# A dispatch kernel: eight early blocks numbered from two batches, the last batch's chain first on each engine, and a ring of 11 block pairs

## The diff under test

- `NEARLY` falls from 16 to 8: four pairs are numbered early, from the counts of batches 0 and 1; the other sixteen late. The early loads wait for the sends of two batches instead of three, the late ones for those of batches 2 and 3.
- The ring of block pairs has 11 buffers instead of 7, four of them in `pt[0]`.
- Of the eight shared steps six come first, one stands after the four early pairs, one at the end.
- The sync queue reads the table entries of the early pairs, and of the first two late pairs, before it waits for the sends.
- On PE, ScalarE, VectorE and GpSimd the routing of batch 2 moves into the last attention tiles, and residual, normalisation, routing and rank of batch 3 move up by one or two steps. Ties and score splitting of batch 2 move from GpSimd to VectorE; GpSimd sends batch 1 before it copies batch 2.
- The rows of `zs` are numbered by partition first, so that each partition's results of a batch are contiguous when read back.

```diff
-RING = 7
+RING = 11
+XRING = 7
-NEARLY = 16
+NEARLY = 8
 NES = NEARLY // 2
 FRONT = 6
-SEQ = [("shared", s) for s in range(FRONT)] + [("pair", s) for s in range(NSB)] + [("shared", s) for s in range(FRONT, NSH)]
+LATE_AHEAD = 2
+SEQ = [("shared", s) for s in range(FRONT)] + [("pair", s) for s in range(NES)] + [("shared", FRONT)] \
+    + [("pair", s) for s in range(NES, NSB)] + [("shared", s) for s in range(FRONT + 1, NSH)]
...
-        xblk = [x_all[:, k * 2 * ROW:(k + 1) * 2 * ROW] for k in range(RING)]
+        xblk = [x_all[:, k * 2 * ROW:(k + 1) * 2 * ROW] for k in range(XRING)] \
+            + [pt[0][:, k * 2 * ROW:(k + 1) * 2 * ROW] for k in range(RING - XRING)]
...
+        def counts_ps(k):
+            return ps_lg[:, 2 * BANK + QUART:2 * BANK + QUART + E] if k == 0 else ps_x[:, 2 * NT * E:2 * NT * E + E]
...  (sync)
             sp.wait_ge(tab_ready, 1)
-            sp.wait_ge(sent, 16 * 2 * NT * (B - 1))
-            for s in range(RING):
-                load_pair(s)
+            early = [fetch(s) for s in range(NES)]
+            sp.wait_ge(sent, 16 * 2 * NT * 2)
+            for s in range(NES):
+                load_pair(s, *early[s])
...
-            for s in range(RING, NES):
-                load_pair(s)
             sp.wait_ge(tab_ready, 2)
+            late = [fetch(s) for s in range(NES, NES + LATE_AHEAD)]
             sp.wait_ge(dead_in, 16)
             sp.wait_ge(fill_in, 16 * E)
-            sp.wait_ge(sent_last, 16 * 2 * NT)
+            sp.wait_ge(sent_last, 16 * 2 * NT * 2)
             for s in range(NES, NSB):
-                load_pair(s)
+                load_pair(s, *(late[s - NES] if s < NES + LATE_AHEAD else fetch(s)))
...
+            results = zs[0:2 * B * S, :].rearrange("(p i s) d -> p i s d", p=P, s=2)
             for b in range(B):
-                sp.dma_start(zl[b], zs[2 * b * S:2 * (b + 1) * S, :].rearrange("(t p s) d -> p t s d", p=P, s=2)).then_inc(zl_in[b], 16)
+                sp.dma_start(zl[b], results[:, b * NT:(b + 1) * NT]).then_inc(zl_in[b], 16)
...  (gpsimd)
             split_scores(1)
+            send(1, range(NT))
             second_copy(2)
-            send(1, range(NT))
-            break_ties(2)
-            chosen_scores(2)
+            send(2, range(1))
             rstd2_step(3)
-            split_scores(2)
-            send(2, range(NT))
+            send(2, range(1, NT))
             second_copy(3)
             send(3, range(NT))
...  (vector, attention tiles, i up to NI + 1)
-                if t == 1 and b >= 2:
+                if t == 1 and 2 <= b < B:
                     router_scores(b - 2)
+                if i == NI:
+                    block_counts(0)
+                    router_scores(B - 2)
+                    router_softmax(B - 2)
+                if i == NI + 1:
+                    ties_here(B - 2)
+                    choose(B - 2)
+                    carry_step(B - 2)
...  (vector, expert steps j; the new order, whole)
+                if j == 0:
+                    slots(B - 2); places(B - 2); split_here(B - 2); weights(B - 2)
+                if j == 3:
+                    router_scores(B - 1)
                 if j < NSTEP:
                     p_step(j)
+                if j == 0:
+                    residual(B - 1)
+                if j == 3:
+                    router_softmax(B - 1); ties_here(B - 1)
                 if j < NSTEP:
                     gate(j)
+                if j == 0:
+                    stats2_step(B - 1); average2(B - 1)
+                if j == 1:
+                    shift2(B - 1)
+                if j == 3:
+                    choose(B - 1); carry_step(B - 1)
+                if j == 4:
+                    slots(B - 1); places(B - 1); split_here(B - 1); weights(B - 1)
                 if j >= 2:
                     move_y(j - 2)
+                if j == 2:
+                    block_rows(0); note_taken()
+                if j == 5:
+                    block_counts(1); block_rows(1)
...  (tensor, expert steps j)
-                if j == 3:
-                    turn_x2(B - 1)
+                if j == 0:
+                    rank_tokens(B - 2)
+                    turn_ao(B - 1)
                 if j < NSTEP:
                     up(j)
                 if j == 0:
-                    turn_ao(B - 1)
-                if j == 1:
                     project(B - 1)
-                if j == 5:
-                    rank_tokens(B - 1)
+                if j == 2:
+                    turn_x2(B - 1)
                 if 1 <= j <= NSTEP:
                     turn_h(j - 1)
-                if j == 1:
-                    rank_tokens(B - 2)
                 if j >= 2:
                     down(j - 2)
-                if j == 3:
+                if j == 2:
                     router(B - 1)
+                if j == 4:
+                    rank_tokens(B - 1)
...  (host)
-    token = (np.arange(NI)[None, :] * P + np.arange(P)[:, None]).astype(np.int32)
+    place = (np.arange(P)[:, None] * NI + np.arange(NI)[None, :]).astype(np.int32)
```

More of the change, by code:

```diff
@@ L260, in _, with fetch @@
             sp.dma_start(xs[DEAD:DEAD + E * P, :], fill[E * P:2 * E * P, :]).then_inc(dead_in, 16)
[L262 to L265, removed]
+            def fetch(s):
                 _, rows = nc.values_load_multi_w_load_instructions(
@@ L271, in load_pair @@
                     skip_runtime_bounds_check_because="a count of at most 8 comparisons that hold")
+                return rows, second
+            def load_pair(s, rows, second):
+                k = s % RING
+                if s >= RING:
+                    sp.wait_ge(z_done[k], 32 * (s // RING))
                 for i in range(2):
@@ L377, in send @@
             def send(b, tiles):
-                if tiles[0] == 0:
+                if 0 in tiles:
                     pool.wait_ge(pads, 11)
@@ L384, in send @@
                     i = b * NT + t
-                    done = sent_last if b == B - 1 else sent
+                    done = sent_last if b >= 2 else sent
                     pool.indirect_dma_start(xs, bass.IndirectOffsetOnAxis(ap=idx_a[:, i:i + 1].bitcast(u32), axis=0),
@@ L551, in _ @@
                     move_pt(i - 1, 1)
+                if i == NI:
+                    move_x2(B - 2)
                 if t == 2 and b >= 1:
                     move_aot(b - 1)
-                if t == 0 and b >= 2:
+                if t == 0 and b >= 2 and i < NI:
                     move_x2(b - 2)
@@ L557, in _ @@
                     q_upper(QUERY_SLOTS.index(i) + 1)
+                if t == 3 and b >= 1:
+                    normalise2(b - 1)
                 if i < NI:
@@ L563, in _ @@
                     move_xt(QUERY_SLOTS.index(i + 1) + 1)
-                if t == 3 and b >= 1:
-                    normalise2(b - 1)
                 if t == 1 and b >= 2:
@@ L571, in _ @@
                     move_block(j + 1)
+                if j == 0:
+                    move_aot(B - 1)
                 if j == 3:
-                    move_x2(B - 1)
-                if j == 4:
                     router_exp(B - 1)
@@ L577, in _ @@
                     move_u(j)
-                if j == 0:
-                    move_aot(B - 1)
+                if j == 2:
+                    move_x2(B - 1)
                 if j >= 1:
@@ L583, in _ @@
                     tanh_step(j)
-                if j == 2:
+                if j == 1:
                     normalise2(B - 1)
@@ L626, in logits @@
                 dve.tensor_reduce(m, src, AX, ALU.max).then_inc(mx_ready, 1)
+                if t == 3 and b >= 1:
+                    shift2(b - 1)
                 dve.wait_ge(mx_ready, i + 1)
@@ L646, in residual, with stats2_step @@
                 dve.tensor_tensor(acc[:, rows], t_bank(1) if b == B - 1 else ps_x[:, :], acc[:, rows], ALU.add).then_inc(x1_ready, 1)
-            def ln2(b):
+            def stats2_step(b):
                 dve.wait_ge(x1_ready, b + 1)
@@ L651, in ln2, with average2 @@
                     dve.bn_stats(stats2[:, 6 * i:6 * i + 6], tile_of(acc, i)).then_inc(ln2_stats, 1)
+            def average2(b):
                 for i in range(b * NT, (b + 1) * NT):
@@ L727, in places, with ties_here, split_here @@
                 dve.tensor_tensor(tok(eqb[:, :]), tok(posm[:, :]), per_token(pos_b), ALU.is_equal).then_inc(eqb_ready, 1)
-            def last_ties():
+            def ties_here(b):
                 lower = cst[:, C_LT:C_LT + E * E].unsqueeze(1).broadcast_to([P, NT, E * E])
                 eq3 = ceq[:, :].rearrange("p (t n) -> p t n", t=NT)
-                dve.wait_ge(gcmp, 2 * B)
+                dve.wait_ge(gcmp, 2 * b + 2)
                 dve.tensor_tensor(eq3, eq3, lower, ALU.mult).then_inc(ties_ready, 1)
-                dve.wait_ge(ties_ready, B)
+                dve.wait_ge(ties_ready, b + 1)
                 dve.tensor_tensor(cgt[:, :], cgt[:, :], ceq[:, :], ALU.add).then_inc(gcmp_ready, 1)
[L737 to L741, removed]
+            def split_here(b):
```

(82 more changed lines are left out.)

## The computation

```python
x = x + attention(layernorm(x), ctx)          # x: 4 x 512 x 128, ctx: 4 x 77 x 128, 16 heads of 8
xf = layernorm(x).reshape(2048, 128)
scores = softmax(xf @ gate_w.T)               # 8 experts
_, idx = top_k(scores + gate_b, 2)
rw = zeros(2048, 8).at[arange(2048)[:, None], idx].add(take_along_axis(scores, idx, -1))
h  = silu((xf @ w1 + b1) * (xf @ w3 + b3))    # for each expert, 128 -> 176
oe = h @ w2 + b2                              # 176 -> 128
y  = einsum('te,ted->td', rw, oe)
z  = expert(xf, sw1, sb1, sw3, sb3, sw2, sb2) # the shared expert
x  = x + y + z
```

## The kernel as it stood

| what | value |
|---|---|
| time, median of 3 runs | 241.12 us (240.09 to 241.16) |
| profiled execution: its own time / its span | 240.84 us / 238.7 us |
| busy share: PE / DVE / ACT / POOL | 75% / 62% / 45% / 50% |
| chain that ended last: PE / DVE / DMA / SPq / issue / POOL | 25% / 21% / 14% / 13% / 12% / 9% |
| PE idle before the block transposes (L1094) | 17.4 us, of it 15.1 us ended by the load `w_up<-w2m` |
| ACT idle before the move of the transposed blocks (L520) | 20.7 us |
| result load `vw<-zs`, four of 512 KB | median 5.9 us from issue to landing |
| span from 127 to 140 / from 140 to 153 | PE busy 8.26 / 8.21 of 13 us, granted clock 0.83 / 0.65 |

### Profiler output for the unedited kernel

How to read it: one execution, slowest core, us unless ns; L and a number is a source line. 1 busy time by engine, 2 the same in 40 slices (tenths; PEclk the granted TensorE clock), 3 DMA queues, 4 the chain that set the end, 5 groups by cost and what they waited for, 6 DMA issues and landing times.

```text
span 238.7 us, 4203 instructions
## 1 busy us (share of the span) xinstructions
PE 178.0 (75%) x1308; PEld 143.2 (60%) x1308; DVE 149.2 (62%) x372; ACT 108.3 (45%) x215; POOL 119.6 (50%) x143
## 2 busy tenths in 40 slices
PE   0744998996999699859866708789598969999400
PEld 0613887895998599859645506567475747666300
DVE  4469979879689978961588461865244443444244
ACT  0413864755674556462536302355364555655000
POOL 2299750401972277227825720377746554756400
PEclk9999999999999799979997965999999999999955
DMA  6300101189030011001100112245333332311195
GB/s 172 141 3 3 18 5 7 9 323 413 35 114 25 17 37 57 4 0 45 45 0 25 45 47 61 69 117 139 105 95 94 84 109 74 104 37 49 47 329 191
DMA packets 20392, 19.68 MB, mean 82 GB/s; under 512 B 8211, under 2 KB 17299, under 8 KB 20100
## 3 DMA queue, kind: packets, MB, share of 16 engines
q1 hardware_dynamic: 17681, 14.62, 20.5%
q0 software_dynamic: 2304, 4.79, 5.5%
q10 hardware_dynamic: 387, 0.01, 0.1%
HBM read 13.42 MB, written 6.91 MB: 85 GB/s over the span
## 4 chain that ended last, share of the span: by engine, by line
PE 25%; DVE 21%; DMA 14%; SPq 13%; issue 12%; POOL 9%; ACT 5%; POOLq 1%
PE ps_m L1016 7%; PE ps_t L997 5%; DVE lg L630 4%; DVE mx L626 4%; DMA zs<-vw,x_all 4%; DMA w_up<-w2m 4%; SPq L273 4%; POOL xs L386 3%; PE ps_lg L1117 3%; DMA vw<-zs 3%; POOL xs L388 3%; SPq L274 3%; SPq L266 2%; PE ps_lg L984 2%; SPq L286 2%
## 5 line engine op out<-in xcount | busy, mean ns | idle before, releaser
L395 POOL DMA_INDIRECT zs<-vw,x_all x40 | 38.6, 964 | 23.0 <-DVE vw L824 15.7
L1117 PE MATMUL ps_lg<-w_up_sb,xbt 128*128 (+1 forms) x112 | 40.4, 485 | 0.3 <-ACT xbt L520 0.3
L1016 PEld LDWEIGHTS ps_m<-vw,pt 128*128 128x128 f32 x320 | 38.2, 194 | 1.6 <-issue 1.0
L1016 PE MATMUL ps_m<-vw,pt 128*128 128x99 f32 (+1 forms) x320 | 38.9, 277 | 0.0
L802 DVE TENSOR_TENSOR lg<-ps_lg,lg 128x352 f32<-128x352 f32 x28 | 14.7, 524 | 31.8 <-ACT lg L526 30.1
L487 ACT ACTIVATE lg<-lg 128x1232 f32<-128x1232 f32 x16 | 19.7, 1231 | 30.1 <-DVE lg L630 30.1
L997 PE MATMUL ps_t<-cst,lg 128*128 128x128 f32 x160 | 26.3, 302 | 7.8 <-ACT lg L487 4.6
L495 ACT ACTIVATE pt<-ps_t 128x512 f32<-128x512 f32 (+1 forms) x48 | 23.3, 518 | 12.6 <-PE ps_t L997 12.2
L997 PEld LDWEIGHTS ps_t<-cst,lg 128*128 128x128 f32 x160 | 20.0, 157 | 11.7 <-ACT lg L487 6.5
L386 POOL DMA_INDIRECT xs<-xpa,idx_a x16 | 15.9, 996 | 20.3 <-DVE xpa L750 16.1
L810 DVE SCALAR_TENSOR_TENSOR h_sb<-lg 128x352 f32<-128x352 f32 x28 | 14.7, 525 | 16.0 <-ACT lg L538 15.4
(11 more groups left out here) (170 smaller groups left out, 354.9 us busy)
## 6 DMA issues: line engine op xcount, KB each, us to landing
x_all<-xs SPq DMA_DIRECT2D x40, 66.0 KB, 1.9
vw<-zs SPq DMA_DIRECT2D x4, 512.0 KB, 5.9
w_up_sb<-w_up SPq DMA_DIRECT2D x1, 1584.0 KB, 6.8
up_last_sb<-up_last SPq DMA_DIRECT2D x1, 1584.0 KB, 10.1
out<-acc SPq DMA_DIRECT2D x4, 256.0 KB, 2.7
x_all<-x SPq DMA_DIRECT2D x1, 768.0 KB, 6.5
w_up<-w2m SPq DMA_DIRECT2D x20, 32.0 KB, 2.1
zs<-vw,x_all POOLq DMA_INDIRECT x40, 2.3
```

Source lines behind the costliest of these rows:

```text
L395: pool.indirect_dma_start(zs, bass.IndirectOffsetOnAxis(ap=xblk[k][:, i * ROW + P:i * ROW + P + 1].bitcast(u32), axis=0), yo[k][:, i * D:( ...
L1016: last = pe.matmul(ps_m[:, o + w0:o + w1], tile_of(pt[i % 2], c), vw[:, v0 + w0:v0 + w1], start=(c == 0), stop=(c == NZC - 1))
L1117: last = pe.matmul(dst, tile_of(xbt[j % 2], i), w_up_sb[:, cols], start=True, stop=True)
```

## On the chip

Run time went down by 5.8%.

The changed kernel took 226.68 us (median of 4 runs, 224.92 to 227.75) against 240.61 us for the kernel before beside it (4 runs, 239.22 to 241.16): ratio 0.942, 95% interval 0.935 to 0.950. The profiled execution took 227.75 us, its span was 225.5 us. An execution over 1.5% above the fastest of its kernel counts as slow, and every median and ratio in this document is of the others.

The account below looks back on a forecast made before the run. The expert stage was taken to wait on its dispatch, no engine full. Last product 159 + 15 x 2.76 = 200.4 us, then 24.4 less 1.5: span 223.3, plus 2.4, about 225.5 us; range 219 to 232.

Parts of the forecast that it names:

- The last batch's chain ahead of the steps that need pairs: Before the expert stage's pair steps: last sends start near 141 instead of 152.62 us, landed near 153.5.
- All late pairs follow the landing of the last sends, the first one gated at 159 us: Expert stage: sixteen late pairs follow the last landing; first gated about 159 us, last product 200.4 instead of 214.25.
- the prediction's charge for the extra table work: Expert stage: the extra table work was charged to the shared steps, with no separate size given.
- The ring of 11 no longer binds and a step costs 2.76 us: Late pairs: load queue needs 2.56 us a pair, a step 2.76 us, against 3.17 us each with 7 buffers.
- Four early pairs keep TensorE busy meanwhile: Expert stage until the last sends land: four early pairs and one shared step keep TensorE busy; no separate size.
- The attention ends 2 us later because of batch 2's routing: End of attention: some 2 us later, since batch 2's routing stands before its last normalisations.
- Contiguous result reads save 1.5 us at the end: From the last pair's product to the end, 24.4 us before: contiguous result reads may save 1.5 us.
- The time exceeds the span by 2.4 us: Whole kernel: 2.4 us added to the forecast span of 223.3 us, giving about 225.5 us.
- The strongest way to slower that was named: Expert stage: no earlier landing (164.7), load queue 3.2 us a pair; last product 218, time 245 us; slower 0.03.

## Afterwards

### Why the prediction was right

The prediction was that the expert stage waits on its dispatch and that the change removes this, for 225.5 us in a range of 219 to 232; 226.68 us were measured. **The main cause of the gain is that TensorE no longer waits for block pairs to be loaded: 15.1 us of such waits became 0, and the stretch from the first gating product (VectorE's product that gates the first step's values) to the end of the span fell from 122.2 to 107.1 us.** That both figures fell by 15.1 us is partly chance: up to step 5 the stretch gained 1.3 us more than the wait of 8.1 us that fell away there, and the end came 1.6 us later after step 27. Some of the stretch's gain is also work that was moved ahead of it: from a point ahead of nearly all moved work (VectorE's fourteenth division of attention results) the gain is 13.3 us. Of the pieces put back alone, the earlier chain of the last batch is worth the most: with that chain at its old steps the stretch grew by 6.9 us, with TensorE waiting 3.6 us for the last batch's count and 2.1 us for a pair load.

- *The last batch's chain ahead of the steps that need pairs.* Right. In the kernel before TensorE ran the last batch's rank at 146.8 us, behind the stall of 8.1 us, though its input was ready at 141.7. The last sends were forecast near 141 us and came at 139.8 instead of 152.6. With the chain put back they came about 7 us later against the first product.
- *All late pairs follow the landing of the last sends, the first one gated at 159 us.* The product came at 160.8, and not because of the landing: TensorE never waited for a late pair. The first late pair's last load was issued at 152.65 us, which with the 2.0 us to landing means about 154.7 us, and its blocks were turned at 155.85; the margin is some 1.2 us. So the number came out near for a reason that lay close beside the one given. What set it were steps 5 to 7, where TensorE waits for VectorE, which from 141.9 to 145.4 us numbers the late blocks between two gating products (2.5 us at 145.96, the longest wait left). From the first product to the first late one 40.5 us were forecast (159 less 118.5) and 42.4 were measured: the prediction's charge for the extra table work was too small by 1.9 us. In the repeated execution the product came at 158.7 us, but only because that execution reached its first product 2.1 us earlier.
- *The ring of 11 no longer binds and a step costs 2.76 us.* Right: steps 13 to 25 took 33.2 instead of 38.1 us. The ring alone is worth less: the stretch changed by 4.6 us when only the ring is changed in the kernel before, and by 2.0 us when only it is put back, where these twelve steps took 35.0 us. Why it costs little when put back is argued, not shown: the scatters are no longer queued behind the last sends (before the change the scatters of the first four pairs ran back to back from 162.7 to 172.8 us), and the eight fill writes are issued by 148.4 us, ahead of the last landing, instead of 166.2. One round of the ring is a load, a step and a scatter. The Trainium skill, "DMA: Bandwidth & Descriptors", section "Anatomy of one DMA — SWDGE (gpsimd) path", puts about 2.0 us of fixed cost on each DMA of GpSimd's path, whatever its size. The trace agrees, with a median of 2.2 us to landing for a scatter; the sync queue's loads, of which that section does not speak, took 1.9 us for a 66 KB block and 2.0 for a 32 KB weight.
- *Four early pairs keep TensorE busy meanwhile.* Right, and the stall of 8.1 us before pair 0 went. The prediction gave the early pairs' numbering from two batches no rival; the runs show that it was not needed for this. With numbering from three batches alone put back the stretch was 107.2 us, as without it, with batch 2's routing alone put back late no wait on a load came back, and with both TensorE waited 2.8 us before the first pair. Even then most of the gain stayed: that kernel took 228.1 us, 0.953 of the kernel before.
- *The attention ends 2 us later because of batch 2's routing.* Right in size. The first product's own time does not show it (118.4 us, and 116.3 in a repeated execution, against 116.46 before), since executions differ by as much in earlier work (see the last section). From VectorE's fourteenth division of attention results, ahead of which hardly any moved work stands, to the first product it took 11.6 us before and 13.5 us in both executions of the changed kernel: 1.9 us more. With batch 2's routing alone put back late it was 12.5 us, so about half of it is that routing's.
- *Contiguous result reads save 1.5 us at the end.* Mis-sized: from the first read's issue to the end 13.3 us became 12.3, a gain of 1.0 us. VectorE's last sums now follow each other without a wait (217.67 to 223.11 us), where two reads had come late before. From the last pair's product to the end the gain was 1.1 us (24.4 to 23.3); the last two pairs are only one step from the end, and their four scatters queue up on GpSimd (207.03 to 210.82 us). No run separated the layout from the order of the steps.
- *The time exceeds the span by 2.4 us.* That was the median of the kernel before less the span of one execution; the execution's own time was 2.1 us above its span, and 2.25 us in the changed kernel.

The strongest way to slower that was named, no earlier landing and 3.2 us per pair in the load queue, did not come: the last sends started 12.8 us earlier, and the queue needed 2.5 to 2.6 us in most pairs, with single ones up to 3.6.

What stays open: no run put back everything that lifts the stall before pair 0 at once, so how the 9.4 us between steps 0 and 5 divide between batch 2's routing, the two-batch numbering and the last batch's chain was not measured in full. The table entries read ahead, the shared step behind the early pairs and the new rows of the results were in every variant of the changed kernel, so what they are worth was not measured.

### What to carry to other kernels

When a stage waits for data that an earlier chain of small operations produces on several in-order engines, look in each engine's program for what stands ahead of that chain: here one step's block, waiting for a load, held up the rank on which the last loads depended. Pieces of one change can stand in for each other, so undo them singly and together before one is named as the cause. A deeper ring pays only up to the next wall: added alone it uncovered a 2.9 us stall behind the fill writes.

### What the runs showed of the hardware that was not expected

One and the same attention code ended at different times: the first gating product of the changed kernel came at 118.4 us in one execution and at 116.3 us in another, and in the variant with the ring of 7 at 121.6 us. The granted clock has a part in this, but not the part that its mean over the first 20 us (0.82, 1.00 and 0.81) suggests. In the execution with 118.4 us VectorE's fourth division of attention results still started 0.4 us ahead of the other (43.64 against 44.07). It lost 1.3 us at one idle time of TensorE, of 1.28 us before the matmul at 46.90 us; the profile names no releaser, and the kernel has TensorE wait there for the loads that place the values of the other batches. It lost another 1.4 us between 55.6 and 68.8 us, where after a pause of TensorE (busy 1.4 of the 3 us from 54 to 57) the granted clock stood at 0.50 from 58 to 60 us, and at 1.00 in the other execution after the same pause: eight transposes took 1.74 us instead of 1.09. With the ring of 7 4.4 of the 5.3 us were lost between 103.7 and 118.9 us, where after a pause the clock stood at 0.50 from 105 to 118 us, against 104 to 106 in the other. 1.00 stands for 2.4 GHz and half of it for 1.2 GHz; a value between is a mix of the two within the stretch. The Trainium skill, "TensorE: Matmul & The Clock Gate", section "Part 1: The HAM clock gate (the "warmup" mystery)", says that the clock follows how busy the engine has been and, of its rise, that the moment differs from run to run. The traces agree, and show it of the fall too: the same instructions after the same pause got 0.50 in one execution and 1.00 in the other. The expert stage, measured from its own first product, repeated to 0.1 us (107.1 and 107.2), while executions of the changed kernel ranged from 224.92 to 228.95 us.
